# A graph network: the tables that registers are loaded from, as 32-bit integers instead of 16-bit ones

## What was changed

Three tables change their type from unsigned 16-bit to signed 32-bit integers. What is written into them, and the instructions that write and read them, stay where they are. Each takes twice the room in SBUF.

```diff
-        base_u = sb("base_u", [1, PAIRS], U16, counting)
+        base_u = sb("base_u", [1, PAIRS], I32, counting)
...
-            bucket_r = sb("bucket_r", [1, SPANS], U16, tables)
-            tile_r = sb("tile_r", [1, SPANS], U16, tables)
+            bucket_r = sb("bucket_r", [1, SPANS], I32, tables)
+            tile_r = sb("tile_r", [1, SPANS], I32, tables)
```

## The program it belongs to

```python
edge_index = jnp.stack([src, dst])
x = _layernorm(x + _L0_gnn_ref(x, ..., edge_index), axis=-1)             # two convolutions over the edges, log-softmax
x = _layernorm(x + _L1_gnn_ref(x, edge_index, W1, b1, W2, b2), axis=-1)  # sum of neighbours, two dense layers
x = _layernorm(x + _L2_gnn_ref(edge_index, edge_type_100, x, ...), axis=-1)
x = _layernorm(x + _L3_gnn_ref(x, W, b, gamma, beta, src, dst), axis=-1) # normalized sum, dense, batch norm, elu
```

```python
def direction(idx, etype, W):
    row, col = idx[0], idx[1]
    norm = compute_norm(row, col, n)
    m = ccorr(x[col], rel_full[etype]) @ W
    m = m * norm[:, None]
    return jax.ops.segment_sum(m, row, num_segments=n)
```

## Where the time went without the edit

| | |
|---|---|
| Time, median of 3 runs | 3414.44 us (3411.36 to 3416.87) |
| Span of the profiled execution | 3408.0 us, from the first to the last instruction; no time of its own beyond the span is given |
| Busy: PE, PEld, DVE, ACT, POOL | 1980.3, 1527.4, 1962.0, 1359.3, 2274.5 us |
| Scatters L260 on POOL | 784, 778.3 us busy, 352.3 us idle before them |
| Gathers L1412 on POOL | 1568, 1494.3 us busy, 552.5 us idle before them |
| TensorE clock granted, mean | 0.656 of full speed |

### Its profile

How to read it: one execution, slowest core, us unless ns; L and a number is a source line. 1 busy time by engine, 2 the same in 40 slices (tenths; PEclk the granted TensorE clock), 3 DMA queues, 4 the chain that set the end, 5 groups by cost and what they waited for, 6 DMA issues and landing times.

```text
span 3408.0 us, 43753 instructions
## 1 busy us (share of the span) xinstructions
PE 1980.3 (58%) x12073; PEld 1527.4 (45%) x12074; DVE 1962.0 (58%) x5137; ACT 1359.3 (40%) x3329; POOL 2274.5 (67%) x2359
## 2 busy tenths in 40 slices
PE   0027777775768567555655555455555555555557
PEld 0014434442434366555655554345545545554444
DVE  7848888884242455444444444456666656666663
ACT  3236666661031165433543433154433443443322
POOL 0777777777777677777777777177777777777200
PEclk9995565555889555555555555677776776767768
DMA  1000000000850232222222221253323323332172
GB/s 37 1 1 2 2 2 1 2 2 17 157 78 2 52 75 61 53 53 53 52 55 53 53 53 38 55 128 79 79 79 79 79 70 79 79 80 78 30 157 47
DMA packets 182981, 183.50 MB, mean 54 GB/s; under 512 B 78966, under 2 KB 155746, under 8 KB 181987
## 3 DMA queue, kind: packets, MB, share of 16 engines
q1 hardware_dynamic: 107313, 101.77, 13.4%
q0 software_dynamic: 75424, 78.83, 9.5%
HBM read 153.48 MB, written 26.94 MB: 53 GB/s over the span
## 4 chain that ended last, share of the span: by engine, by line
POOL 41%; issue 25%; DVE 18%; PE 7%; DVEq 4%; DMA 2%; ACT 1%; SPq 1%; ACTq 0%; POOLq 0%; PEldq 0%
POOL sorted_edges L260 23%; POOL adj_again_middle L1412 19%; DVE adj_again_middle L1507 6%; DVE acc L1489 6%; PE psum L1562 3%; DVE adj_again_middle L1518 2%; DVEq L1481 1%; DVEq L1489 1%; PE psum L1037 1%; DVE oh_t L1475 1%; DVEq L1482 1%; DVE runs L393 1%; DMA l_v<-in_L_gnn_beta 1%; ACT adj_again_middle L1450 1%; DMA adj_again_middle<-gather_table,gidx_s 1%
## 5 line engine op out<-in xcount | busy, mean ns | idle before, releaser
L1412 POOL DMA_INDIRECT adj_again_middle<-gather_table,gidx_s x1568 | 1494.3, 953 | 552.5 <-issue 475.5
L260 POOL DMA_INDIRECT sorted_edges<-rec,row_i x784 | 778.3, 993 | 352.3 <-issue 258.7
L1450 ACT ACTIVATE adj_again_middle<-cst,lo_s 128x125 f32<-128x125 f32 x1664 | 527.3, 388 | 1102.8 <-PE psum L1562 1093.9
L1562 PE MATMUL psum<-adj_again_middle,oh_s 128*125 x3328 | 694.3, 378 | 389.1 <-issue 243.6
L1562 PEld LDWEIGHTS psum<-adj_again_middle,oh_s 128*125 128x125 f32 x3328 | 637.3, 287 | 421.8 <-issue 420.5
L1536 PE MATMUL psum<-rel_parts,oh_t 128*128 128x96 bf16 (+1 forms) x4704 | 541.9, 292 | 457.8 <-DVE adj_again_middle L1507 260.2
L1489 DVE TENSOR_TENSOR acc<-acc,psum 125x64 f32 (+1 forms) x1664 | 420.1, 252 | 555.9 <-issue 298.0
L1536 PEld LDWEIGHTS psum<-rel_parts,oh_t 128*128 128x128 bf16 x4704 | 471.3, 134 | 502.7 <-issue 273.9
L1507 DVE TENSOR_TENSOR adj_again_middle<-adj_again_middle,psum 128x256 f32<-128x256 f32 (+1 forms) x784 | 399.5, 551 | 346.7 <-DMA adj_again_middle<-gather_table,gidx_s 206.8
L651 PE MATMUL psum<-oh_dst,oh_src 128*125 128x500 bf16 x784 | 426.5, 618 | 135.3 <-DVE oh_dst L607 118.1
L618 DVE TENSOR_TENSOR adj<-adj,psum 125x500 f32 x392 | 260.5, 665 | 76.9 <-issue 75.6
(11 more groups left out here) (371 smaller groups left out, 1091.0 us busy)
## 6 DMA issues: line engine op xcount, KB each, us to landing
tb<-sorted_types SPq DMA_DIRECT2D x392, 128.0 KB, 3.1
adj_again_middle<-gather_table,gidx_s POOLq DMA_INDIRECT x1568, 2.5
adj_saved<-adj SPq DMA_DIRECT2D x6, 2734.4 KB
sorted_edges<-rec,row_i POOLq DMA_INDIRECT x784
adj_again_middle<-adj_saved SPq DMA_DIRECT2D x3, 2734.4 KB
adj_again_last<-adj_saved SPq DMA_DIRECT2D x2, 2734.4 KB
adj_again_first<-adj_saved SPq DMA_DIRECT2D x1, 2734.4 KB
gather_table<-scaled SPq DMA_DIRECT2D x12, 224.0 KB
```

Source lines behind the costliest of these rows:

```text
L260: nc.gpsimd.indirect_dma_start(rec_d[c // HC], bass.IndirectOffsetOnAxis(ap=row_i[:, c:c + 1], axis=0), rec[:, c, :], None).then_inc(sent. ...
L1412: nc.gpsimd.indirect_dma_start(gx[g % DEEP][:, k, :], None, table_d[d], bass.IndirectOffsetOnAxis(ap=gidx_s[:, t:t + 1], axis=0),).then_in ...
L1450: sq = nc.scalar.activation(sq_s[:, k, :], iota[:, 0:LO], ACT.Square, bias=lo_s[:, t:t + 1], scale=-1.0)
L1562: mm = nc.tensor.matmul(ps_out[j % (BEHIND + 1)][:, k * d:(k + 1) * d], oh_s[j % OH_S][:, k, :], prod[:, bass.ds(tiles[j % MANY * GROUP + ...
```

## On the chip

The kernel now needs 1.2% less time.

| | before | changed |
|---|---|---|
| Time, median | 3412.9 us (3410.46 to 3416.87, 4 runs) | 3372.22 us (3371.72 to 3373.24, 4 runs) |
| Ratio to before, 95% interval | | 0.9882 (0.987 to 0.9894) |
| Span of the profiled execution, and its time | 3408.0 us | 3370.4 us, 3372.2 us |

The kernel is 41 us, 1.2%, faster. Both kernels have the same instructions in the same order on every engine (only L1801 is a COPY now instead of a CAST). The three register loads answer to the earlier trace rows; columns as there.

A forecast was written before the change was run, and what follows sets the result against it. POOL's queue was taken to pace much of the span, with VectorE's and TensorE's register loads pacing the second edge pass. With no change in price per register, nothing was added to the 3414.44 us median: 3414.4 us, range 3350 to 3435.

The forecast's parts named there:

- x: Register loads: change in the price of one register, in ns, when the tables go to 32 bits; taken as 0.
- The price of a 32-bit register: Step setting the register loads' new price from loads of one 32-bit register; chose no change, 3414.4 us.
- the lower bound: Register loads: only the first register of a load is dear and the rest cost nothing.
- a price cheaper in a row: Rival on register loads: neighbouring full words fetch faster than half words; 3358 us at half price; chance 0.29.
- The 16-bit price: VectorE's loads before the change: 220 ns for each register and 67 ns once per load.
- Second pass, 1.66x up to a limit of 53 us: Second edge pass: both engines' loads lie on the path, 1664 registers; gain ends at POOL's pace.
- First pass, tail of 0.03x: First edge pass: a cheaper load gains only after POOL is done, in two VectorE loads of 32 registers together.
- Counting stage, nothing for a cheaper load: Counting stage: cheaper loads gain nothing, because POOL's scatters end last.
- "3358" and "3354" for the cheaper case: Forecast times in us with register loads at half price and at a price of nothing.
- 6.4 us around the span: Time outside the profiled span: median 3414.44 less span 3408.0; changes were added to the median.
- "The loads matter less than the chain says": Rival, second pass: adds cover TensorE's load, so half of 1.66x goes; no time or chance of its own.
- The estimate from "Runtime: NRT & Kernel Launch": Register loads: about 200 ns per register even in bulk, whatever the width; 44 us less, about 3370.

The follow-up runs named there:

- forms: The changed kernel with only every second 32-bit word of bucket_r used and tile_r in signed 16 bits: 3411.45 us in one run (before: 3409.04).
- sizes: The changed kernel with 14 registers to a load in the counting stage instead of 28, and 8 in the passes instead of 16: 3372.8 us in one run.
- shifted: The changed kernel with bucket_r starting 4 bytes and tile_r 8 bytes into its room: 3412.87 us in one run (before: 3414.66).
- bucket_only: The kernel before with only bucket_r, VectorE's table in the edge passes, in 32 bits: 3363.07 us, ratio 0.9858.
- tile_only: The kernel before with only tile_r, TensorE's table in the edge passes, in 32 bits: 3375.81 us, ratio 0.9896.
- base_only: The kernel before with only base_u, the counting stage's table, in 32 bits: 3415.38 us, ratio 1.0012.
- no_add: The changed kernel with the add L1518 left out of the second pass, second product written in the sum's place: 3347.77 us, ratio 0.9814.
- psum_add: The kernel before with bucket_r and tile_r in 32 bits and the add L1518 taking its second input from PSUM: 3339.02 us, ratio 0.979.

## Looking back

### Why the prediction was right or wrong

The time lies in the range, but only because the range was drawn wide enough for a rival that had a chance of 0.29. The forecast of the likeliest case was wrong: it said no change, with x = 0.

- **The step that failed** is "The price of a 32-bit register", "I take x = 0, the value nearest to the four later loads on TensorE's queue". The loads of one register said that a 32-bit register costs what a 16-bit one does, and for one register that is true (four of 306 to 309 ns here too). What they could not show is the second to the sixteenth. Measured, x = 63 - 220 = -157 ns on VectorE, and (1106 - 3789) / 16 = -168 for a load on TensorE's queue. I had named as the lower bound that all but the first register cost nothing, and gave a price cheaper in a row 0.29. The price wasn't "nothing" but 63 ns, and its condition is not width alone but neighbouring words, taken in fours, in a load that starts at a multiple of 16 bytes (forms, sizes, shifted).
- **The 16-bit price** of 220 ns and the 67 ns once held: it didn't depend on where a load starts, since loads of 28 half words, 56 bytes apart, all took 6225 to 6242 ns except the first.
- **Second pass, 1.66x up to a limit of 53 us.** Right: the last add is 27.1 us after the last gather's start where it was 80.6, which is 53.5 us. bucket_only and tile_only show the limit: each load alone brings nearly all. The slope of 1.66x is not shown by any run, since every run with a quick load ends at POOL's pace.
- **First pass, tail of 0.03x.** Right: 0.032 x 157 = 5.0 us, and the rows show 4.9.
- **Counting stage, nothing for a cheaper load.** Right as to a gain (base_only). That it might cost was not thought of: the scatters end 4.7 us later in the changed kernel. Whether the quicker counting stage is the reason stays open.
- **"3358" and "3354" for the cheaper case** were 14 to 18 us too low. With x = -157 my sum is 3414.4 - 53 - 5 = 3356.4, and 3372.2 was measured, 15.8 more. The largest term that is missing is POOL's own pace, which I took as fixed at 1.257 us for a gather. It isn't: +16.6 us in the second pass. The first gather came 3.9 us later. And 4.6 us go the other way: I put 6.4 us around the span, but each execution whose span is listed has 1.7 to 1.9 us there, so the profiled execution of the kernel before was a quicker one than its median.
- **Why the gathers became slower.** no_add and psum_add show the cause, the add L1518 that reads both inputs from SBUF. The excess over 0.945 us, summed over the second pass's gathers, was 7 us before the change and 23.5 after it, because 71 gathers instead of 23 begin within 0.3 us after an add. Why there are more of them stays open. An obvious account is that VectorE now starts a group when a gather lands, which would put its add at a fixed distance from a later gather. The trace doesn't bear it out: of the 128 groups that had waited for a gather 46 have such an add, and of the 68 that had not, 25, the same share.
- **"The loads matter less than the chain says"** has half an answer: TensorE's load did matter (tile_only gains 36 us). Whether it was worth all of its share of 1.66x or only a part isn't shown, because the limit hides it.
- **The Trainium skill.** The estimate from "Runtime: NRT & Kernel Launch", section "Instruction fetch mechanics", about 200 ns per register even in bulk, has the measurements of 220 and 233 ns near it for 16-bit words and words at odd places; for aligned 32-bit words the measured 63 ns decides against it. On the gathers, "SBUF — State Buffer", section "Who interferes with whom", says that a VectorE instruction with two SBUF inputs contends with a GpSimd instruction that reads SBUF, and that one with at most one, outside the modes that use two ports, does not. The gathers read their indices from SBUF (gidx_s), and the runs agree (763.80 us of gathers against 741.35 and 740.88). The rule would have put a question mark at the 53 us before the result.

### What to carry to other kernels

A row for one element says nothing about a run of them: where a bulk price is disputed, ask for a row with two counts, or keep the whole gap in the chances. Load registers from 32-bit tables, four or more in a row, each load starting at a multiple of 16 bytes; check in the trace that all loads of a line take the same time. When a change hands the bound to another engine, look at what the first engine does to the new bound's own instructions: here an add with both inputs in SBUF beside POOL's gathers cost a third of the gain, and moving one input to PSUM gave back more than was lost (ratio 0.979 against 0.9882).

### What the runs showed of the hardware

- A register load has one price per word (220 ns on VectorE, about 233 on TensorE's queue) and another, 63 ns, for 32-bit words side by side, in fours, in a load that starts at a multiple of 16 bytes from the table's start (16 words 1099 ns, 28 words 1850). A shift of 4 bytes takes a load of sixteen from 1099 to 3607 ns, and a shift of 8 bytes on TensorE's queue from 1106 to 3804.
- One slow load in two can hide in a median: with 14 registers the median of the line is 2377 ns, which no load took.
- GpSimd's indirect DMA instruction, 0.94 us by itself, takes 1.2 to 1.45 us when it begins within 0.3 us after VectorE has begun to add two SBUF operands of 128x512 f32 (71 of 71 in the changed kernel), and at most 0.95 when one of them is in PSUM (77 of 77 in psum_add). The other gathers of that pass take at most 1.07 us in every trace. Beside the smaller adds of the first pass (128x256) the same order of starts costs less: 0.95 to 1.21 us in the changed kernel.
- POOL has a pause of 3.0 to 4.6 us (once 7.0) roughly every 148 us in its long row of scatters. The one near 835 us is longer: 7.1 to 8.5 us in the seven traces with a 16-bit base_u and 10.4 to 12.7 in the seven with a 32-bit one. That it has to do with the adjacency being stored at that time is a guess.
